# Cross attention's key and value projections made during the quantising of the first attention's output, value bias on GpSimd

## The diff under test

The keys' blocks and ten value tiles are made by TensorE right after the last head of the first attention; the remaining three value tiles (four pieces) come after the projection of the output and ahead of the transposes of X. ScalarE empties all of them, the values without a bias, and GpSimd then adds the values' bias in SBUF in two instructions, of 10 and of 3 tiles. ScalarE waits for a new semaphore, which VectorE raises when it has read the last head's result, before it writes the keys. ScalarE's root for the layernorm now stands behind the copies of the last value pieces. TensorE waits for the bias before the cross attention starts.

```diff
--- before.py
+++ after.py
@@ -78,10 +78,11 @@
 A0 = attention_plan(True, S)
 A1 = attention_plan(False, C)
 
-ACT_ITEMS = [("xiT", 4), ("z", T), ("qk0", 16), ("o0", H), ("yiT", 4), ("xT0", 8), ("kT", 8), ("pT", 4 * T),
+ACT_ITEMS = [("xiT", 4), ("z", T), ("qk0", 16), ("o0", H), ("kT", 8), ("vxa", 10), ("yiT", 4), ("vxb", 4),
+             ("xT0", 8), ("pT", 4 * T),
              ("xT1", 8), ("wk", 4), ("xT2", 8), ("wq", 4), ("xT3", 8), ("o1", H),
              ("xqT", 4), ("gam", 4), ("hT", T)]
-DVE_ITEMS = [("attn0", A0["items"]), ("yo", T), ("vx", CT + 1), ("qx", 2 * T), ("down", T),
+DVE_ITEMS = [("attn0", A0["items"]), ("yo", T), ("qx", 2 * T), ("down", T),
              ("k1", 8), ("q1", 8), ("v1", CT + 1), ("attn1", A1["items"]), ("ff1", T)]
 
 
@@ -280,19 +281,19 @@
         names = """ld_x ld_w ld_const ld_ctx ld_wx ld_mask0 ld_mask1 ld_ff0 ld_lin ld_ff1 ld_proj
             wabs wtot wq_done xi_ready sq_ready ms_ready rms_root pads
             rot_done cast_h rest_done cast_m low_done km_ready km_loaded
-            st0 p0 nm0 st1 p1 nm1 ld_op0_0 ld_op0_1 ld_op0_2 ld_nm0_0 ld_nm0_1 ld_nm0_2
+            turned0 turned1 st0 p0 nm0 st1 p1 nm1 ld_op0_0 ld_op0_1 ld_op0_2 ld_nm0_0 ld_nm0_1 ld_nm0_2
             ld_op1_0 ld_op1_1 ld_op1_2 ld_nm1_0 ld_nm1_1 ld_nm1_2
             yi_ready lnroot lnvar lnstat normed
-            sc_ready sc_used msk_read s_ready px_ready
+            v0_ready sc_ready sc_used msk_read s_ready px_ready
             sg_ready h_ready gu_ready
             kf_full kf_ready ks_acc xk_step xk_copied qf_full qf_ready ks_full ksb_ready kv_full kv_ready
             den_full den_read rden_ready kvo_full kvo_copied bc_full bc_used ot_full ot_copied add_full add_done
             pj_zero xq_ready w1abs w1tot slab_ready yb_ready hb_ready hi_ready
             y_used y_ready chain stored h1_full h1_free h1_pad""".split()
         s = {n: sem(n) for n in names}
-        S0 = dict(A0, scale=1.0, v_pads=4, st=s["st0"], pr=s["p0"], nm=s["nm0"], ld_op=[s["ld_op0_%d" % i] for i in range(NB)],
+        S0 = dict(A0, scale=1.0, v_pads=4, st=s["st0"], pr=s["p0"], nm=s["nm0"], turned=s["turned0"], ld_op=[s["ld_op0_%d" % i] for i in range(NB)],
                   ld_nm=[s["ld_nm0_%d" % i] for i in range(NB)])
-        S1 = dict(A1, scale=1.0 / DH ** 0.5, v_pads=17, st=s["st1"], pr=s["p1"], nm=s["nm1"], ld_op=[s["ld_op1_%d" % i] for i in range(NB)],
+        S1 = dict(A1, scale=1.0 / DH ** 0.5, v_pads=17, st=s["st1"], pr=s["p1"], nm=s["nm1"], turned=s["turned1"], ld_op=[s["ld_op1_%d" % i] for i in range(NB)],
                   ld_nm=[s["ld_nm1_%d" % i] for i in range(NB)])
         def rot_view(n):
             return rot[n % 2].rearrange("p (t d) -> p t d", t=4 if n else T)
@@ -549,6 +550,26 @@
             attention(S0, "attn0", "o0")
 
 
+            def cross_inputs(name, first, last_):
+                for n, (j, x0, x1) in enumerate(VX[first:last_]):
+                    b = RA.to_fill(pe, name, n)
+                    for k in range(KD):
+                        last = pe.matmul(b[:, x0:x1], ctxT[:, k, P * j:P * j + P], wx0[:, 2, k, x0:x1],
+                                         start=k == 0, stop=k == KD - 1)
+                    last.then_inc(RA.full, 1)
+
+            pe.wait_ge(s["ld_wx"], 144)
+            pe.wait_ge(s["ld_ctx"], 16)
+            for o in range(KD):
+                for c in range(4):
+                    w = min(512, CP - 512 * c)
+                    b = RA.to_fill(pe, "kT", 4 * o + c)
+                    for k in range(KD):
+                        last = pe.matmul(b[:, 0:w], wx0[:, 1, k, P * o:P * o + P], ctxT[:, k, 512 * c:512 * c + w],
+                                         start=k == 0, stop=k == KD - 1)
+                    last.then_inc(RA.full, 1)
+            cross_inputs("vxa", 0, 10)
+
             pe.wait_ge(s["yi_ready"], 1)
             transpose_tiles("yiT", xi, bf=True)
             RA.all_emptied(pe, "yiT")
@@ -561,26 +582,10 @@
                     last.then_inc(RD.full, 1)
 
 
-            pe.wait_ge(s["ld_wx"], 144)
-            pe.wait_ge(s["ld_ctx"], 16)
-
+            cross_inputs("vxb", 10, CT + 1)
             transpose_tiles("xT0", X, normed=0)
-            for o in range(KD):
-                for c in range(4):
-                    w = min(512, CP - 512 * c)
-                    b = RA.to_fill(pe, "kT", 4 * o + c)
-                    for k in range(KD):
-                        last = pe.matmul(b[:, 0:w], wx0[:, 1, k, P * o:P * o + P], ctxT[:, k, 512 * c:512 * c + w],
-                                         start=k == 0, stop=k == KD - 1)
-                    last.then_inc(RA.full, 1)
-            for n, (j, x0, x1) in enumerate(VX):
-                b = RD.to_fill(pe, "vx", n)
-                for k in range(KD):
-                    last = pe.matmul(b[:, x0:x1], ctxT[:, k, P * j:P * j + P], wx0[:, 2, k, x0:x1],
-                                     start=k == 0, stop=k == KD - 1)
-                last.then_inc(RD.full, 1)
-            RA.all_emptied(pe, "kT")
-            RD.all_emptied(pe, "vx")
+            RA.all_emptied(pe, "xT0")
+            pe.wait_ge(s["v0_ready"], 2)
 
             def cross_queries(t, n):
 
@@ -1045,16 +1050,25 @@
                 for n in range(3):
                     take_operands(4 + 3 * g + n)
             attention(S0, v_0, lambda h: h // 4)
-            copy_transposed("yiT", xiT, bf=True)
-            root(1)
-            copy_transposed("xT0", XT)
             act.wait_ge(s["ld_wx"], 144)
+            act.wait_ge(s["turned0"], 1)
             for o in range(KD):
                 for c in range(4):
                     w = min(512, CP - 512 * c)
                     b = RA.to_empty(act, "kT", 4 * o + c)
                     act.activation(kT0[:, o, 512 * c:512 * c + w], b[:, 0:w], ACT.Identity,
                                    bias=bx0[:, 2 + o:3 + o]).then_inc(RA.free, 1)
+
+            def copy_inputs(name, first, last_):
+                for n, (j, x0, x1) in enumerate(VX[first:last_]):
+                    b = RA.to_empty(act, name, n)
+                    act.activation(v0[:, j, x0:x1], b[:, x0:x1], ACT.Copy).then_inc(RA.free, 1)
+
+            copy_inputs("vxa", 0, 10)
+            copy_transposed("yiT", xiT, bf=True)
+            copy_inputs("vxb", 10, CT + 1)
+            root(1)
+            copy_transposed("xT0", XT)
             with act.Fori(0, T // 2) as i:
                 for u in range(2):
                     t = 2 * i + u
@@ -1210,6 +1224,12 @@
 
             pads(0, True)
 
+            for name, x0, x1 in (("vxa", 0, 10), ("vxb", 10, CT)):
+                RA.all_emptied(pool, name)
+                x = v0[:, x0:x1, :]
+                pool.tensor_tensor(x, x, rows[:, 0, :].unsqueeze(1).broadcast_to([P, x1 - x0, D]),
+                                   ALU.add).then_inc(s["v0_ready"], 1)
+
             pool.wait_ge(s["kf_ready"], 2)
             pool.tensor_copy(ksacc, kfr[0]).then_inc(s["ks_acc"], 1)
             for t in range(1, T):
@@ -1387,7 +1407,12 @@
                     dve.transpose(Ot, o).then_inc(RA.free, 1)
                     RA.emptied(dve, ring_o, h)
                     o = Ot.rearrange("p (n d) -> p n d", d=32)
-                    ch.link(dve.reciprocal(recip, o[:, :, DH]))
+                    ins = dve.reciprocal(recip, o[:, :, DH])
+                    if h < H - 1:
+                        ch.link(ins)
+                    else:
+                        ins.then_inc(A["turned"], 1)
+                        dve.wait_ge(A["turned"], 1)
                     ch.mark(tt(Y[:, :, h * DH:h * DH + DH], o[:, :, 0:DH],
                                recip.unsqueeze(2).broadcast_to([P, T, DH]), ALU.mult))
 
@@ -1443,9 +1468,6 @@
 
 
             dve.wait_ge(s["ld_wx"], 144)
-            for n, (j, x0, x1) in enumerate(VX):
-                o = RD.to_empty(dve, "vx", n)
-                tt(v0[:, j, x0:x1], o[:, x0:x1], rows[:, 0, x0:x1], ALU.add).then_inc(RD.free, 1)
 
             def cross_queries(u, n, slot):
                 o = RD.to_empty(dve, "qx", n, slot)
```

## What the kernel has to compute

```python
# y: output of the first attention (16 heads of 16), 2048 x 256
gamma = max(abs(y), -1) / 127;  y_int = round(clip(y / gamma, -128, 127))
x = layernorm(x + (y_int @ ternary(Wp).T) * gamma * alpha)
# cross attention over ctx, 1601 x 256
q = x @ Wq + bq
k = ctx @ Wk + bk
v = ctx @ Wv + bv
scores = where(mask == 0, -1e9, q @ k.T / sqrt(256))
x = layernorm(x + softmax(scores) @ v)
# then a gated feed-forward layer, and a second layer: linear attention,
# cross attention, quantised feed-forward with a convolution
```

## Baseline

| what | us |
| --- | --- |
| median of 3 runs (2295.44 to 2299.6) | 2296.51 |
| the profiled execution | 2295.32, span 2293.5 |
| TensorE busy in the span | 1907.5 (83%) |
| VectorE busy | 1462.0 (64%) |
| ScalarE busy | 1052.5 (46%) |
| GpSimd busy | 66.1 (3%) |

### Profiler output for the unedited kernel

How to read it: one execution, slowest core, us unless ns; L and a number is a source line. 1 busy time by engine, 2 the same in 40 slices (tenths; PEclk the granted TensorE clock), 3 DMA queues, 4 the chain that set the end, 5 groups by cost and what they waited for, 6 DMA issues and landing times.

```text
span 2293.5 us, 67209 instructions
## 1 busy us (share of the span) xinstructions
PE 1907.5 (83%) x30476; PEld 1171.3 (51%) x30476; DVE 1462.0 (64%) x2013; ACT 1052.5 (46%) x1856; POOL 66.1 (3%) x43
## 2 busy tenths in 40 slices
PE   2258888888859999799999977699999999993696
PEld 1225555555426666455445434255555555551696
DVE  5757777777455555322213545788888787866697
ACT  3416666666722222211100013277777777783342
POOL 1000000000000000000230020000000000000000
PEclk8559999999969999899999998699999999996898
DMA  3021111111011111200000001001010101010000
GB/s 124 1 43 31 31 30 28 27 27 30 3 70 44 57 57 43 83 0 0 0 0 1 0 1 23 17 16 28 16 28 16 28 15 28 16 49 1 1 0 37
DMA packets 24042, 60.33 MB, mean 26 GB/s; under 512 B 13416, under 2 KB 13928, under 8 KB 22888
## 3 DMA queue, kind: packets, MB, share of 16 engines
q1 hardware_dynamic: 23784, 56.38, 10.2%
HBM read 29.99 MB, written 2.10 MB: 14 GB/s over the span
## 4 chain that ended last, share of the span: by engine, by line
PE 60%; DVE 25%; ACT 6%; issue 3%; DMA 2%; SPq 2%; DVEq 1%; POOL 0%; ACTq 0%
DVE mxp L1372 14%; PE ps L469 11%; PE ps L490 7%; PE ps L506 6%; ACT arena L1000 4%; PE ps L603 4%; PE ps L625 4%; PE ps L921 4%; PE ps L658 4%; PE ps L797 2%; PE ps L734 2%; PE ps L699 2%; PE ps L708 2%; PE ps L666 2%; SPq L347 2%
## 5 line engine op out<-in xcount | busy, mean ns | idle before, releaser
L1372 DVE TENSOR_REDUCE mxp<-ps 128x1 f32<-128x1024 f32 (+4 forms) x896 | 817.1, 953 | 229.8 <-PE ps L469 110.2
L1000 ACT ACTIVATE arena<-ps 128x512 f32<-128x512 f32 x1472 | 789.7, 568 | 366.0 <-PE ps L490 238.3
L490 PE MATMUL ps<-arena 99*32 99x512 bf16 (+3 forms) x5888 | 556.8, 369 | 37.0 <-DMA arena<-arena 27.0
L506 PE MATMUL ps<-arena 128*32 128x128 f32 (+3 forms) x11776 | 555.8, 265 | 0.1
L469 PE MATMUL ps<-arena 97*32 97x512 bf16 (+4 forms) x6656 | 462.0, 352 | 99.4 <-DVE mxp L1372 84.7
L506 PEld LDWEIGHTS ps<-arena 128*32 128x32 f32 x11776 | 314.5, 110 | 168.8 <-ACT arena L1000 0.8
L469 PEld LDWEIGHTS ps<-arena 97*32 97x32 bf16 x6656 | 149.9, 97 | 246.9 <-DVE mxp L1372 174.3
L490 PEld LDWEIGHTS ps<-arena 99*32 99x32 bf16 x5888 | 153.2, 94 | 120.4 <-ACT arena L1000 49.2
L603 PE MATMUL ps<-arena 128*128 128x512 f32 (+1 forms) x256 | 92.1, 512 | 7.8 <-DVE X L1471 5.8
L625 PE MATMUL ps<-arena 128*128 128x256 f32 (+1 forms) x416 | 92.7, 380 | 1.6 <-ACT arena L1069 1.6
L921 PE MATMUL ps<-arena 128*128 128x128 f32 x768 | 91.9, 277 | 0.1
(11 more groups left out here) (209 smaller groups left out, 1905.4 us busy)
## 6 DMA issues: line engine op xcount, KB each, us to landing
arena<-arena SPq DMA_DIRECT2D x288, 64.0 KB, 2.4
arena<-in_mask SPq DMA_DIRECT2D x16, 800.5 KB, 4.3
arena<-arena SPq DMA_DIRECT2D x96, 52.0 KB, 2.2
arena<-in_w_lin SPq DMA_DIRECT2D x1, 4096.0 KB, 12.3
arena<-in_w_ff SPq DMA_DIRECT2D x1, 2304.0 KB, 8.6
X<-in_x SPq DMA_DIRECT2D x1, 2048.0 KB, 7.8
arena<-arena SPq DMA_DIRECT2D x128, 2.0 KB
out_x<-X SPq DMA_DIRECT2D x1, 2048.0 KB, 6.3
```

The costliest lines, as they stand in the source:

```text
L490: last = pe.matmul(o[G * g:G * g + G, lo:QC], KT[h % NB][0:KROWS, P * j + G * g:P * j + G * g + G], QT[h % NB][0:KROWS, c * QC + lo:c * QC ...
L506: last = pe.matmul(o[G * g:G * g + G, P * c + G * b0:P * c + P], V[h % 2][:, j, :], Pr[u % 4].rearrange("p (b g i) -> p b g i", b=4, g=4)[ ...
L1000: act.activation(Pr[u % 4][:, lo:QC], SU[u % 2][:, lo:QC], ACT.Exp, scale=A["scale"]).then_inc(A["pr"], 1)
L1372: dve.tensor_reduce(mxp[:, t, a0 // 1024:a0 // 1024 + 1], o[:, 0:w], AX.X, ALU.max).then_inc(RW.free, 1)
```

## Timing with the edit

Faster: a run takes 0.87% less time than it did.

The changed kernel takes 2276.61 us (median of 4 runs, 2276.26 to 2276.73) against 2295.98 us before (4 runs, 2294.79 to 2299.6): a ratio of 0.9913, with a 95% interval of 0.9896 to 0.9930. The profiled execution took 2276.68 us, span 2274.9 against 2293.5.

The account below looks back on a forecast made before the run. TensorE alone was taken to set the pace for 24.1 us of key and value projections; less 2.3, 4.3 and 0.7 us lost, 16.8 us gained. Forecast 2279.5 us, range 2275 to 2285.

Parts of the forecast that it names:

- The main cause: Key and value projections, before the cross queries: 24.1 us in which TensorE alone sets the pace, taken off by the change.
- the clock: Rival tested in the experiments: busy TensorE keeps 2.4 GHz through the quantising, so what follows is faster; no chance given.
- a relieved VectorE: Second rival in the experiments: VectorE gains because the values' bias has gone to GpSimd; no chance given.
- The early work: Beside the quantising: keys (12.1 us) and ten value tiles (8.9 us) start at 626.3 and end near 647.3.
- The feared fall of the clock to half: Beside the quantising: projections take 42 us instead of 21, giving 2300 us; slower had a chance of 0.02.
- The first add of the output's projection: After the quantising: early work ends 3.1 us after the quantised output, following transposes are faster, 2.3 us lost.
- The last three value tiles: After the output projection: about 5.3 us at clock 0.50; copies and table load delay the root, about 4.3 us lost.
- The stretch from the root to the queries: From the layernorm's root through the transposes to the cross queries: only 0.7 us lost, for the last transposed copy.
- the wait for the last transposed copy: After the transposes of X, ahead of the cross queries: costs 0.7 us.
- The sum of the stage: Attention's end to cross queries: 24.1 - 2.3 - 4.3 - 0.7 = 16.8, about 17 us gained.
- its adds: GpSimd's bias adds, 5.9 us for ten tiles and 1.8 for three, hide behind the layernorm and its transposes.

## Afterwards

### Why the prediction was right

The time was forecast at 2279.5 us (2275 to 2285) and measured at 2276.61, against 2295.98 before.

**The main cause was named and is shown.** The key and value projections stood alone on the path, 24.1 us between the transposes of X and the cross queries, while TensorE idled as VectorE quantised. Moving them into that idle time is what gained: with the keys alone moved, the stage from the attention's end to the cross queries shrank by 12.0 us and the kernel took 2284.59 us (ratio 0.9955); with the values too, the stage shrank by 17.9 us and it took 2276.61 us (0.9913). With the same sort of matmuls run there for nothing, so that only the clock was kept, it took 2295.1 us against 2295.18 (95% interval of the ratio 0.9990 to 1.0009). So the gain is not the clock. Nor is it a relieved VectorE for the keys, since VectorE did all its work in the kernel with the keys alone moved. For the values this is argued from the trace and not shown by a run: of their 12.0 us on the path 11.1 were TensorE's matmuls, with one add of VectorE (0.44 us) in the chain.

**The early work ended where it was put.** It was forecast to need 21.0 us from the attention's end; it needed 21.2, at a granted clock of 1.00. The feared fall of the clock to half did not come. The first add of the output's projection was booked 2.3 us late and came 2.0 us late.

**The last three value tiles were mis-sized, by 1.5 us too much.** The forecast had the root 4.3 us late: 2.8 us of matmuls at half clock that run past the moment at which the root is wanted, 0.4 for a copy and 1.3 for the table load. (These three add up to 4.5; the sum used 4.3.) Counted from the first add, the root came after 20.90 us in place of 18.13, so 2.8 us late. The matmuls began 3.1 us before the root was wanted (2.5 forecast) and took 4.26 us (5.3 forecast), since the clock rose from 0.50 to 1.00 while they ran; so they ran over by 1.2 us. The last copy took 0.3 us. The table load, which had stood in a wait of ScalarE at 649.42, did move onto the path, at 1.28 us (673.51), with the root right behind it at 674.80. The Trainium skill, "ScalarE: Activation LUTs", section "What ACT_TABLE_LOAD costs", puts 1283 ns for the load and some 1380 ns for a drain on each switch. The trace agrees with the first. The load starts 0.01 us after the last copy's end and the root 0.01 us after the load's end, so no drain of that size stood ahead of it or behind it here.

**The stretch from the root to the queries was mis-sized, by 0.7 us too little.** Only the wait for the last transposed copy was booked, at 0.7 us, and it took 0.65. But 10.95 - 9.53 = 1.4 us was lost, because the 32 transposes, which the forecast left as long as they were, took 8.84 us in place of 7.99. (The two make 1.5; a gap of 0.1 us that stood ahead of the keys is gone.) In the kernel before, their granted clock was 0.50 until 676 and 0.90 in the two microseconds after that; in the changed kernel it was 1.00 at their start, where TensorE waits for VectorE's normalising, 0.55 from 678 to 680 and 0.50 from there to 684. TensorE's idle time ahead of them doesn't explain it: it was 4.50 us in the kernel before and 3.05 in the changed one, and with all value tiles made beside the quantising it was 4.51 and the transposes took 8.73. Why the clock differed stays open.

**The sum of the stage.** Booked: 24.1 - 2.3 - 4.3 - 0.7 = 16.8. Measured: 24.1 - 2.0 - 2.8 - 1.4 = 17.9. That the two are so close is partly luck, since the 1.5 us too much on the last tiles and the 0.7 us too little on the transposes work against each other. The timed difference, 19.4 us, is larger than the stage's by 1.5. The two profiled executions differ by 18.6: 1.2 us lost ahead of the stage, where nothing was changed, and 1.9 gained behind it, of which 1.4 lie in two stretches where the same instructions met a higher granted clock (0.61 and 0.66 against 0.50). That part was not forecast and isn't owed to the change by any mechanism shown here.

**GpSimd hides its adds only by their place.** They were forecast at 5.9 and 1.8 us and took 5.59 and 1.80. With both adds left out the kernel took 2277.66 us, so they cost nothing. What the forecast did not see is how near the second add is to a cost: it ends 0.30 us before VectorE starts to normalise. With ScalarE's root put ahead of the last copies, the root came 2.75 us earlier, the add ran into the normalising, one of VectorE's 16 instructions took 1.91 us in place of 0.41, and the kernel took 2276.58 us, no better. With the adds left out of that order as well, it took 2271.22 us. The Trainium skill, "SBUF — State Buffer", section "Who interferes with whom", says that the two engines share a port pair which a tensor_scalar in a two-port mode and GpSimd take for a whole instruction each, the later one blocking. The trace fits that: VectorE's instruction, a tensor_scalar, started 0.07 us after GpSimd's and ended 0.16 us after it. In which mode it ran, no run shows.

### What to carry to other kernels

Work whose inputs are long ready belongs under the longest stretch in which its engine idles on the path. Here the part that ended before the idle stretch did gained its full time (the keys: 12.0 of 12.1 us), and the part that ran over it much less (the values: 5.9 of 12.0). Look at what else queues on the engines that empty the results: four small copies put ahead of a root took its table load with them, which had been done early in a wait. Of the 2.8 us that the root came late, 1.2 were the wait for the copies' matmuls, 0.3 the last copy and 1.3 the load. When a critical instruction of VectorE comes earlier, check which GpSimd instruction it now meets.

### What the runs showed of the hardware

- GpSimd's add of 128x768 (1.82 us) held up one VectorE tensor_scalar on fp32 tiles in SBUF to 1.91 us. Its larger adds did not slow VectorE's scalar_tensor_tensor with one tensor input in PSUM and one in SBUF, but few of these met them: one beside the add of 128x2560 in the changed kernel, and three beside the single add of 128x3328 (7.22 us) in the kernel with all values early, at 0.48 us each, as in the kernel before.
- A TensorE kept busy through the quantising (16.6 us of matmuls for nothing, until 643.4) kept the clock at 1.00 until 649, with the transposes of the attention's result (644.8 to 648.1) in between. From 649 it was 0.50, under a projection that keeps TensorE busy for 4.64 of 8 us.
- Stretches far behind a change can find another clock with the same instructions (0.50 against 0.61 and 0.66, 1.4 us in all). Differences of 2 to 3 us between kernels like these have to be read by stage, not from the total: the kernel with all values early had a median 2.5 us lower than the changed one, with a stage of the same 58.3 us and the same ratio to before.
